# Three sums of a step size as accumulating DMA transfers, and a fourth du x B on GpSimd, in a selective scan

### Which function is being tuned?

```python
delta = jax.nn.softplus(delta + delta_bias[None, :, :, None])
def step(h, inp):
    ut, dt, Bt, Ct = inp
    dA = jnp.exp(dt[..., None] * A[None])
    h = dA * h + (dt * ut)[..., None] * Bt[:, :, None, :]
    y = jnp.einsum('bkdn,bkn->bkd', h, Ct)
    return (h, y)
```

### Which lines change?

The three sums go: relu is written straight into `dt`, and GpSimd issues three DMA transfers, SBUF to SBUF, that add `e`, then `sp1` (now 1-w), then `ln w` to it, each after the one before has landed. Their waits stand ahead of the row's product. Row 1 joins the rows whose `du*B` GpSimd makes, so VectorE makes 12 instead of 13. `w` and `minus1` are gone (`xdt` is used again in `w`'s place), `du` is made at row 12 instead of 9, and the parameters of the next tile are loaded at another row.

```diff
-    ON_POOL = (5, 9, 14)
-    MADE_AT = (11, 14, 18)
+    ON_POOL = (1, 5, 9, 14)
+    MADE_AT = (13, 15, 18, 22)
-    B_SLOT[N - 1] = 1
-    PROJECT, TO_X, ABS, EXP, RELU, ADD1, SUB1, LN = 5, 4, 5, 5, 7, 6, 6, 7
-    REST, LOG, DT, DU = 6, 7, 8, 9
-    PARAMS, TAKE, BEGIN_Y = 2, 5, 12
+    PROJECT, TO_X, ABS, EXP, RELU, ADD1, SUB1, LN = 5, 4, 5, 5, 5, 6, 6, 7
+    ADD_E, ADD_W, ADD_LN, DU = 5, 7, 9, 12
+    PARAMS, TAKE, BEGIN_Y = 2, 5, 16
...
@@ ScalarE
-                    nc.scalar.activation(xdt[:], xdt[:], ACT.Relu).then_inc(relu_made, 1)
+                    act.wait_ge(a_made, START + (i - 1) * N)
+                    act.wait_ge(du_made, START + i - 1)
+                    nc.scalar.activation(dt[:, s % 2, :], xdt[:], ACT.Relu).then_inc(relu_made, 1)
...
-                    nc.scalar.activation(sp1[:], w[:], ACT.Identity, bias=minus1[:]).then_inc(wm_made, 1)
+                    nc.scalar.activation(sp1[:], xdt[:], ACT.Identity, bias=1.0, scale=-1.0).then_inc(wm_made, 1)
...
@@ GpSimd
+            def ready(t, s, n):
+                i = t * S + s
+                if n == ADD_E:
+                    pool.wait_ge(relu_made, START + i + 1)
+                    pool.wait_ge(exp_made, START + i + 1)
+                if n == ADD_W:
+                    pool.wait_ge(e_added, 16 * (i + 1))
+                    pool.wait_ge(wm_made, START + i + 1)
+                if n == ADD_LN:
+                    pool.wait_ge(w_added, 16 * (i + 1))
+                    pool.wait_ge(ln_made, START + i + 1)
...
-                    nc.gpsimd.tensor_tensor(e[:], e[:], sp1[:], ALU.subtract).then_inc(rest_made, 1)
-                    nc.gpsimd.tensor_tensor(e[:], e[:], w[:], ALU.add).then_inc(log_made, 1)
-                    nc.gpsimd.tensor_tensor(dt[:, s % 2, :], xdt[:], e[:], ALU.add).then_inc(dt_made, 1)
+                if n == ADD_E:
+                    pool.dma_start(dt[:, s % 2, :], e[:], accum_op=ALU.add).then_inc(e_added, 16)
+                if n == ADD_W:
+                    pool.dma_start(dt[:, s % 2, :], sp1[:], accum_op=ALU.add).then_inc(w_added, 16)
+                if n == ADD_LN:
+                    pool.dma_start(dt[:, s % 2, :], xdt[:], accum_op=ALU.add).then_inc(dt_made, 16)
...
+                    if nxt:
+                        ready(*nxt, n)
                     nc.gpsimd.tensor_tensor(p[:, n % PB, :], h[:, n, :], c_[:, i % CB, :], ALU.mult).then_inc(p_made, 1)
```

More of the change, by code:

```diff
@@ L34, in __init__ @@
     def __init__(self, nc, ctx, tag):
-        self.nc, self.ctx, self.tag, self.sems = nc, ctx, tag, []
+        self.nc, self.ctx, self.tag, self.sems, self.first = nc, ctx, tag, [], []
     def sb(self, name, shape, dt=F32):
@@ L41, in ps, with sem, also @@
         return self.ctx.enter_context(self.nc.psum_tensor(f"{self.tag}_{name}", list(shape), dt))
-    def sem(self, name):
+    def sem(self, name, start=START):
         self.sems.append(self.ctx.enter_context(self.nc.semaphore(f"{self.tag}_{name}")))
+        self.first.append(start)
         return self.sems[-1]
+    def also(self, sem, start):
+        self.sems.append(sem)
+        self.first.append(start)
     def start(self):
@@ L51, in _ @@
             def _(sp):
-                for sem in self.sems:
+                for sem, start in zip(self.sems, self.first):
                     sp.sem_clear(sem)
-                    sp.sem_inc(sem, START)
+                    if start:
+                        sp.sem_inc(sem, start)
 def binarize(nc, w2_in, w1_in, wd_in, cv_in, mean2, mean1, mean6, w2_out, w1_out, wd_out, cv_out):
@@ L335, in selective_scan @@
 def selective_scan(nc, tag, groups, height, width, halves, u_of, y_of, b_in, bc_in, r_in, par, wdt, sel_b,
-                   ident_d, rdt, scaled, shared, r_rows):
+                   ident_d, rdt, scaled, shared, r_rows, e_added, w_added, dt_made):
     L = height * width
@@ L354, in selective_scan @@
     B_SLOT = {n: r % BB for r, n in enumerate(n for n in range(N) if n not in ON_POOL)}
-    B_SLOT[N - 1] = 1
-    PROJECT, TO_X, ABS, EXP, RELU, ADD1, SUB1, LN = 5, 4, 5, 5, 7, 6, 6, 7
-    REST, LOG, DT, DU = 6, 7, 8, 9
-    PARAMS, TAKE, BEGIN_Y = 2, 5, 12
+    PROJECT, TO_X, ABS, EXP, RELU, ADD1, SUB1, LN = 5, 4, 5, 5, 5, 6, 6, 7
+    ADD_E, ADD_W, ADD_LN, DU = 5, 7, 9, 12
+    PARAMS, TAKE, BEGIN_Y = 2, 5, 16
     PIECES = 4
-    STORE_Y, FETCH_B, FETCH_R = 6, 14, 1
+    STORE_Y, FETCH_B, FETCH_R, FETCH_P = 6, 14, 1, 7
     per_tile = 32 * PIECES
@@ L407, in selective_scan @@
         yacc = sb("yacc", [128, L])
+        tick = sb("tick", [128, N])
         parm = sb("parm", [128, par.shape[-1]])
@@ L419, in selective_scan @@
         e = sb("e", [128, C])
-        w = sb("w", [128, C])
-        minus1 = sb("minus1", [128, 1])
         dt = sb("dt", [128, 2, C])
@@ L452, in selective_scan @@
         ln_made = sem("ln_made")
[L453 to L456, removed]
         du_made = sem("du_made")
@@ L471, in P @@
             return parm[:, o:o + n] if k is None else parm[:, o + k:o + k + 1]
+        for added in (e_added, w_added, dt_made):
+            t_.also(added, 0)
         t_.start()
@@ L548, in tile @@
                             load_rt(nxt[0], s + 2 - S)
+                    if n == FETCH_P and s + 2 == S and nxt:
+                        sp.wait_ge(dt_mm, START + t * S + S)
+                        load_params(nxt[1])
                     if n == FETCH_B and (s + 2 < S or nxt):
                         sp.wait_ge(b_spread, START + (t * S + s + 1) * ND)
-                        if s + 2 == S:
-                            load_params(nxt[1])
                         if s + 2 < S:
@@ L665, in _ @@
             nc.scalar.preload_act_table_set("natural_log_exp_and_others")
-            act.wait_ge(minus1_made, START + 1)
             def project(t, s):
                 act.wait_ge(dt_mm, START + t * S + s + 1)
-                act.wait_ge(dt_made, START + t * S + s)
+                act.wait_ge(du_made, START + t * S + s)
                 if s == 0:
@@ L682, in softplus @@
                     act.wait_ge(x_made, START + i + 1)
-                    act.wait_ge(log_made, START + i)
+                    act.wait_ge(du_made, START + i)
                     nc.scalar.activation(sp1[:], xdt[:], ACT.Abs).then_inc(abs_made, 1)
@@ L686, in softplus @@
                     act.wait_ge(abs_made, START + i + 1)
-                    act.wait_ge(dt_made, START + i)
                     nc.scalar.activation(e[:], sp1[:], ACT.Exp, scale=-1.0).then_inc(exp_made, 1)
                 if n == RELU:
-                    act.wait_ge(abs_made, START + i + 1)
-                    nc.scalar.activation(xdt[:], xdt[:], ACT.Relu).then_inc(relu_made, 1)
+                    act.wait_ge(x_made, START + i + 1)
+                    act.wait_ge(a_made, START + (i - 1) * N)
+                    act.wait_ge(du_made, START + i - 1)
+                    nc.scalar.activation(dt[:, s % 2, :], xdt[:], ACT.Relu).then_inc(relu_made, 1)
                 if n == ADD1:
                     act.wait_ge(exp_made, START + i + 1)
-                    nc.scalar.activation(w[:], e[:], ACT.Identity, bias=1.0).then_inc(w_made, 1)
+                    act.wait_ge(relu_made, START + i + 1)
+                    nc.scalar.activation(xdt[:], e[:], ACT.Identity, bias=1.0).then_inc(w_made, 1)
                 if n == SUB1:
                     act.wait_ge(w_made, START + i + 1)
-                    nc.scalar.activation(sp1[:], w[:], ACT.Identity, bias=minus1[:]).then_inc(wm_made, 1)
+                    nc.scalar.activation(sp1[:], xdt[:], ACT.Identity, bias=1.0, scale=-1.0).then_inc(wm_made, 1)
                 if n == LN:
                     act.wait_ge(wm_made, START + i + 1)
-                    nc.scalar.activation(w[:], w[:], ACT.Ln).then_inc(ln_made, 1)
+                    nc.scalar.activation(xdt[:], xdt[:], ACT.Ln).then_inc(ln_made, 1)
             def exp_a(t):
@@ L716, in tile @@
                     if n == 0:
-                        act.wait_ge(dt_made, START + t * S + s + 1)
+                        act.wait_ge(dt_made, 16 * (t * S + s + 1))
                     act.wait_ge(h_made, START + t * I + i - AB + 1)
@@ L747, in _ @@
         def _(pool):
-            nc.gpsimd.memset(minus1[:], -1.0).then_inc(minus1_made, 1)
+            def ready(t, s, n):
[9 more added lines that the diff above has]
+                    pool.wait_ge(ln_made, START + i + 1)
             def step_sizes(t, s, n):
                 i = t * S + s
-                if n == REST:
-                    pool.wait_ge(wm_made, START + i + 1)
-                    nc.gpsimd.tensor_tensor(e[:], e[:], sp1[:], ALU.subtract).then_inc(rest_made, 1)
-                if n == LOG:
-                    pool.wait_ge(rest_made, START + i + 1)
-                    pool.wait_ge(ln_made, START + i + 1)
-                    nc.gpsimd.tensor_tensor(e[:], e[:], w[:], ALU.add).then_inc(log_made, 1)
[L759 to L763, removed]
```

(17 more changed lines are left out.)

### What does the profiler show before the change?

One profiled execution on the slowest core, in us unless ns is written; L12 is line 12 of the kernel. 1 busy time (PEld: TensorE's weight loads), 2 busy tenths in 40 slices (PEclk: granted clock), 3 DMA queues, 4 the chain that ended last, 5 costly groups with the idle time before them and its releaser, 6 DMA issues. The chain is left out here.

```text
span 15680.1 us, 152765 instructions
## 1 busy us (share of the span) xinstructions
PE 11127.6 (71%) x35656; PEld 5583.8 (36%) x35656; DVE 12097.7 (77%) x11212; ACT 6942.0 (44%) x8851; POOL 10832.2 (69%) x5782
## 2 busy tenths in 40 slices
PE   6537777777777777766677777777777777668466
PEld 3322222222222222243333333333333334456255
DVE  2339999999999999644799999999999997242355
ACT  6544444444444444424444444444444444213144
POOL 0019999999999999200799999999999996004100
PEclk6769989998999999767899999999999999758765
DMA  3337777777777777432566666666666665343411
GB/s 102 99 99 190 191 192 190 193 189 194 192 193 190 194 189 192 140 101 73 150 185 185 185 185 185 184 183 184 185 184 186 184 185 164 85 136 93 101 52 45
DMA packets 1051902, 2482.60 MB, mean 158 GB/s; under 512 B 290401, under 2 KB 388969, under 8 KB 1033649
## 3 DMA queue, kind: packets, MB, share of 16 engines
q1 hardware_dynamic: 1051057, 2473.45, 59.1%
HBM read 2234.19 MB, written 238.73 MB: 158 GB/s over the span
## 5 line engine op out<-in xcount | busy, mean ns | idle before, releaser
L789 POOL TENSOR_TENSOR l1s_p<-l1s_h,l1s_c 128x704 f32<-128x704 f32 x2304 | 3834.4, 1699 | 189.2 <-PE l1s_psY L628 134.2
L789 POOL TENSOR_TENSOR l0s_p<-l0s_h,l0s_c 128x1024 f32<-128x1024 f32 x1536 | 3582.2, 2352 | 106.9 <-PE l0s_psY L628 76.2
L628 PE MATMUL l1s_psY<-l1s_p,l1s_ident 128*128 128x512 f32 (+1 forms) x9216 | 3437.5, 508 | 106.3 <-DVE l1s_yacc L853 92.2
L628 PE MATMUL l0s_psY<-l0s_p,l0s_ident 128*128 128x512 f32 x6144 | 3209.6, 657 | 118.4 <-DVE l0s_yacc L853 109.0
L720 ACT ACTIVATE l1s_a<-l1s_dt,l1s_A 128x704 f32<-128x704 f32 x2304 | 1954.2, 848 | 2514.2 <-DVE l1s_h L842 2507.0
L720 ACT ACTIVATE l0s_a<-l0s_dt,l0s_A 128x1024 f32<-128x1024 f32 x1536 | 1712.9, 1115 | 2525.5 <-DVE l0s_h L842 2508.7
L628 PEld LDWEIGHTS l1s_psY<-l1s_p,l1s_ident 128*128 128x128 f32 x9216 | 1735.2, 207 | 1686.7 <-issue 1376.3
L842 DVE TENSOR_TENSOR_SCAN l0s_h<-l0s_a,l0s_h,l0s_b 128x1024 f32<-128x1024 f32 x936 | 2173.9, 2343 | 0.0
L842 DVE TENSOR_TENSOR_SCAN l1s_h<-l1s_a,l1s_h,l1s_b 128x704 f32<-128x704 f32 x1248 | 2064.7, 1674 | 0.0
L628 PEld LDWEIGHTS l0s_psY<-l0s_p,l0s_ident 128*128 128x128 f32 x6144 | 1266.4, 210 | 1549.4 <-issue 1260.4
L827 DVE TENSOR_TENSOR l1s_b<-l1s_du,l1s_psB 128x704 f32<-128x704 f32 x1872 | 1627.3, 869 | 201.0 <-PE l1s_psB L618 144.0
(11 more groups left out here) (312 smaller groups left out, 15677.7 us busy)
## 6 DMA issues: line engine op xcount, KB each, us to landing
l1s_c<-bc SPq DMA_DIRECT2D x2304, 352.0 KB, 3.7
l0s_c<-bc SPq DMA_DIRECT2D x3072, 256.0 KB, 4.3
l1s_brow<-bc SPq DMA_DIRECT2D x432, 352.0 KB, 5.0
l0s_brow<-bc SPq DMA_DIRECT2D x576, 256.0 KB, 5.3
signs<-l0a_sg SPq DMA_DIRECT2D x32, 768.0 KB, 9.7
l0b_S<-signs SPq DMA_DIRECT2D x16, 1536.0 KB, 12.3
a<-l2b_A SPq DMA_DIRECT2D x16, 1536.0 KB
l2c_A<-a SPq DMA_DIRECT2D x32, 768.0 KB, 11.2
```

The source lines that it names most:

```text
L628: mm = nc.tensor.matmul(psY[:, x:y], ident[:], p[:, n % PB, x:y], start=(n == 0), stop=(n == N - 1))
L789: nc.gpsimd.tensor_tensor(p[:, n % PB, :], h[:, n, :], c_[:, i % CB, :], ALU.mult).then_inc(p_made, 1)
```

### How fast was the old version?

| | before |
|---|---|
| time, median of 3 (lowest to highest) | 15669.01 us (15659.47 to 15670.94) |
| profiled execution: own time / span | 15681.87 / 15680.1 us |
| VectorE busy | 12097.7 us, 77% of the span |
| GpSimd busy | 10832.2 us, 69% |
| TensorE matmul busy | 11127.6 us, 71% |
| ScalarE busy | 6942.0 us, 44% |
| `l0s_c` load, 256 KB: issue to landing, median | 4.3 us |
| `l1s_c` load, 352 KB: issue to landing, median | 3.7 us |
| DMA queue q1 (issued by the sync engine) | 59.1% of the 16 engines' span |

### What was predicted before the run?

GpSimd and VectorE share the bound, VectorE alone after the change: at most 520 us less, about 15150. Issue time on GpSimd leaves 200 us, DMA crowding takes 30, so 170 less: 15500 us, range 15270 to 15860.

### Did it help?

Run time went up by 12.3%.

| | before | after |
|---|---|---|
| time, median (lowest to highest) | 15666.02 us (15659.47 to 15670.94), 4 runs | 17600.03 us (17587.22 to 17609.8), 4 runs |
| profiled execution: own time / span | 15681.87 / 15680.1 us | 17600.36 / 17598.5 us |
| VectorE / GpSimd busy, share of the span | 77% / 69% | 67% / 60% |
| one block of `l0s` | 54.7 us | 60.7 us |
| one block of `l1s` | 39.2 us | 48.3 us |

The ratio is 1.1234 (95% interval 1.1215 to 1.1254): the change makes the kernel slower by 1934 us. A block holds 16 products, so its length is the stretch times 16, divided by the count of products in it (for `l0s` after: 5000 x 16 / 1318 = 60.7). The blocks account for nearly all of the loss: 96 x 6.0 + 144 x 9.1 = 1886 us.

What follows compares the result with a forecast made beforehand.

Steps and rivals of the forecast that it cites:

- The work of the two engines: Per block in l0s and l1s: GpSimd's work 51.8 and 37.4 us with issues, VectorE's 51.2 and 35.9.
- The 1 us for an issue: On GpSimd: issuing a transfer of 128 rows takes about 1 us, 3 per block, an estimate without a row.
- From work to time: Block length as GpSimd's work plus today's gap: 53.2 us in l0s, 38.8 in l1s, 200 us less in all.
- today's gap of 1.2 to 1.4 us: Difference between GpSimd's work and the block length before the change, taken to stay the same after it.
- the 53.2 written: Forecast length in us of one l0s block, from GpSimd's work of 51.8 and today's gap.
- A transfer must land within about two rows (6.8 us); a c load takes 4.3 us, so mostly it does.: Adding transfers on the DMA engines: judged by a c load's 4.3 us, they mostly land within 6.8 us.
- The three transfers as separate costs: The block's three adding transfers: about 1 us of GpSimd issue each, and each to land within about two rows.
- Room in the DMA engines: DMA engines in l0s: from 78% busy to past 90% with the added transfers; 30 us off the gain.
- The strongest way to the other side: Issues of 1.5 us or more, or late landings holding GpSimd's next product: about 15850 us; slower overall had chance 0.35.

### Why was the prediction wrong?

The main cause: the change replaces three additions that took GpSimd 2.35 us each (1.70 in the stage of 704 positions) by three transfers that each land 7.0 to 7.6 us (5.8 to 7.8) after their issue, one behind the other. GpSimd runs its instructions in order, and with the waits ahead of its products it stands still 5.7 us per block in the first scan and 8.4 in the second. `du = dt*u` comes late, and VectorE, which had practically no wait for it before, waits 8.0 and 11.2 us per block. With additions in place of the transfers and nothing else changed the kernel took 16316 us instead of 17600: the transfers cost 1284 of the 1934 us.

The other 650 us come from the rest of the change. With additions and with three rows of `du x B` on GpSimd the kernel took 16538 us, so the moved rows alone cost 890 us against the kernel before (15648 on that chip). Moving `du` from row 9 to row 12 in the kernel before, and nothing else but the first `du x B` behind it, costs 631 us. The fourth `du x B` on GpSimd gives 222 us back. These steps add up to the whole loss because each starts where another ends; that is no check. A check is the kernel with transfers and three rows, run once: it took 17793 us, which makes the transfers cost 1255 us there, close to 1284.

Point by point, 15500 us was forecast (range 15270 to 15860) and 17600 measured:

- **The work of the two engines.** Forecast: GpSimd 51.8 and 37.4 us per block with its issues, VectorE 51.2 and 35.9. Measured: 51.4 and 37.3; 51.2 and 35.8. Right. The 1 us for an issue had no row behind it and came out close: 0.84 to 0.87 us.
- **From work to time.** Forecast: a block takes GpSimd's work plus today's gap of 1.2 to 1.4 us. This is the step that failed first. The gap is no constant: it was small before, when VectorE waited 5.9 us for `du` in 5000 us of the first scan. The prediction counted work and asked nowhere when `du` must be ready, nor what `du` at row 12 does to that, though the diff shows it. After, GpSimd's gap is 9.3 us (60.7 - 51.4) and 11.0 us (48.3 - 37.3) per block; VectorE's is 9.5 and 12.5 us, and the wait for `du` is most of it. A slip in the sum is small beside this: 51.8 and the gap of 1.2 us make 53.0 us, not the 53.2 written, about 20 us in all.
- **"A transfer must land within about two rows (6.8 us); a c load takes 4.3 us, so mostly it does."** This step failed too. A landing took 7.0 to 7.6 us in the first scan, not 4.3; the `c` load that it was read from moves 256 KB and adds nothing, the transfer 512 KB. And on GpSimd's queue there is less than two rows between each of the first two issues and the wait for it: the product of one row, and at the first issue one `du x B` more. In one block of the second scan that was 3.6 us of work ahead of the first wait and 2.0 ahead of the second; only the third transfer has three products behind it (5.2 us). In the second scan a row is only 39.2 / 16 = 2.45 us long, and a landing hardly shorter, which fits that the second scan lost more (9.1 us per block against 6.0).
- **The three transfers as separate costs.** They form a chain. With the second one added to another tile, so that two landings follow each other instead of three, the kernel took 17127 us, 473 less, with the same three transfers of the same bytes.
- **Room in the DMA engines.** Forecast: past 90% in the first scan, and 30 us for it. The share was 91% there, as forecast; but the second scan lost more at 65%. The `c` loads landed later (5.7 us instead of 4.3 in the first scan), but GpSimd stood still for none of them. So what crowding cost came through the adding transfers' own landings.
- **The strongest way to the other side.** It named the mechanism, transfers that land after more than two rows and hold GpSimd's next product, but priced it as more work on GpSimd (15850 us), not as a chain that ends at VectorE. Its own figures, 54 to 56 us and 39 to 40 us of work, with the gap of 1.2 and 1.4 us make 15890 to 16230 us, past the top of the range of 15860. The chain that the diff forces, three landings, the products between them and `du`, was not added up: in one block of the second scan it takes 27.1 us of 49, against 11.8 us from the first addition to the end of `du` in the kernel before.

The Trainium skill, page "DMA: Bandwidth & Descriptors", section "Anatomy of one DMA — SWDGE (gpsimd) path", gives a fit for one transfer issued by GpSimd of about 2.0 us plus bytes at 436 GB/s; an estimate from it is 3.2 us for 512 KB and 2.2 us for 64 KB. The traces here show 7.0 to 7.6 us and 4.4 to 5.0 us in the first scan, for transfers that add to what they find, on DMA engines that are 91% and 86% busy in all; the measurement decides. The same page of the Trainium skill, section "Rules for kernel authors", advises to issue a DMA early, compute, and wait on its semaphore late. The runs agree in direction: when the issues began three rows earlier and stood four rows apart, the kernel took 17014 us, 586 less.

What stays open: 260 us of the moved rows (sums at rows 5, 7 and 9, `relu` into `dt`, the next block's `du x B` later, the start of `yacc` and the parameter load at other rows) were not tried one by one. TensorE's granted clock fell from 0.91 to 0.85 in the first scan and from 0.92 to 0.82 in the second, and the runs don't part its share from that of the waits. Nor was an order of rows found that makes the transfers pay: with `du` two rows earlier, right behind the third landing, the changed kernel took 18232 us, 632 more.

### What carries over to other kernels?

Moving work from a busy in-order engine to the DMA engines made this kernel slower, because instructions behind it needed the result sooner than a landing. Write down the chain with landing times, not only the sums of work, and compare it with the deadline of whoever reads the end of it. Count the slack between issue and wait in instructions that really stand between the two on that queue, not in rows of the loop. And when a producer is moved to a later row, as `du` from 9 to 12 here, price that move alone: it cost 631 us with no transfer in the kernel, and moving it back to row 10 with the transfers in place cost another 632.

### What did the runs show of the hardware?

- An accumulating transfer from SBUF to SBUF took the DMA engines more time per byte than the sync engine's transfers, most of whose bytes are broadcast loads of `c` and `brow`: 9.3% of 16 engines' 17598.5 us for 306.75 MB is 85 engine-us per MB, against 55.2% for 2575.70 MB, 60 engine-us per MB.
- Most of its landing is not bytes: 64 KB took 4.4 to 5.0 us in the first scan and 512 KB 7.0 to 7.6 us. With the three issued four rows apart the second and third took 10.6 and 10.9 us for the same 512 KB; why is open.
- Its issue takes GpSimd 0.84 to 0.87 us, nearly the same for 64 KB and 512 KB. One of the three took longer in some runs: 1.05 us with 64 KB in the first scan, 1.12 where it was issued while another was in flight. The next instruction starts 0.6 us after the issue began and takes 0.3 us longer (1.96 instead of 1.67 us), so about 0.9 us is gone.
- The granted TensorE clock fell from 0.91 to 0.85 in the first scan and from 0.92 to 0.82 in the second, with TensorE busy 71% of the stretch instead of 75%, and 67% instead of 75%; TensorE's additions of the products into `psY` took 699 ns instead of 657 in the first. In the kernel with additions and three rows the clock was 0.51 (1.2 GHz) for 3.5 us after TensorE had stood still for 2.98 us, and four additions took 3.52 us there instead of 1.88.
